# A graph kernel's backward operand made in wide pieces at another place, and its threshold ties dropped by seven segments

### Which function is being tuned?

```python
h = jnp.maximum(_layernorm(x), 0.0)
S = adj + eye
Rf = S / S.sum(axis=1, keepdims=True)
Rb = S / S.sum(axis=0)[:, None]
Xf = Xb = Xa = h
for s in range(2):
    logits = (Xa @ W1) @ W2 @ (Xa @ W3).T
    # per row: keep the largest entries until their softmax mass reaches 0.9; of equals the first are kept
    A = softmax(where(keep, logits, -inf))
    Xf, Xb, Xa = Rf @ Xf, Rb @ Xb, A @ Xa
    Z = Z + Xf @ U1[s] + Xb @ U2[s] + Xa @ U3[s]
x = x + layernorm(h + Z) * gamma + beta
# three more layers, each one product with adj
```

### What does the change do?

The loop over 26 blocks that made the backward operand is gone. `column_reciprocals` and `backward(slice(0, 13))` stand at the end of step 0, around the last two attention rows, `backward(slice(13, 26))` and the low part `u_l` behind the first logits of step 1; TensorE waits for them in block 1 of step 1 and no longer at its start. In step 1, ties at the threshold are counted in 7 segments of 512 columns (before: 26 of 128), each of which is dropped or kept as a whole by its own least value; up to eight more are taken out by `match_replace`, and more than eight now raise the flag, which is written at the end of that chain.

```diff
+PARTS = 7
+PARTW = 512
...
                 else:
-                    ts(equal[:, :], cand[:, :], col["t"], None, ALU.is_equal)
-                    v.drain()
+                    ts(equal[:, 0:8 * nseg], cand[:, :], col["t"], None, ALU.is_equal)
+                    v.drain()
+                    v.tensor_reduce(tied[:, :], equal[:, :].rearrange("p (g k) -> p g k", g=PARTS), AX.X, ALU.add)
                     v.tensor_tensor(col["unres"], col["unres"], col["g2"], ALU.max)
-                    v.tensor_reduce(tied[:, :], equal[:, :].rearrange("p (g k) -> p g k", k=8), AX.X, ALU.add)
                     ts(col["tiny"], col["t"], HALF_ULP, None, ALU.mult)
                     v.drain()
+                    v.tensor_tensor_scan(upto[:, :], tied[:, :], tied[:, :], 0.0, ALU.add, ALU.max)
+                    v.drain()
+                    v.tensor_tensor(col["extra"], upto[:, PARTS - 1:PARTS], col["m"], ALU.subtract)
+                    v.drain()
+                    v.scalar_tensor_tensor(gone[:, :], upto[:, :], col["extra"], tied[:, :], ALU.is_le, ALU.mult,
+                                           accum_out=col["whole"])
+                    ts(least[:, :], upto[:, :], col["extra"], None, ALU.is_le)
+                    v.drain()
+                    v.tensor_tensor(col["extra"], col["extra"], col["whole"], ALU.subtract)
+                    v.scalar_tensor_tensor(least[:, :], least[:, :], col["tiny"], col["t"].broadcast_to([P, PARTS]),
+                                           ALU.mult, ALU.add)
+                    v.drain()
+                    ts(col["g"], col["extra"], 8.5, None, ALU.is_gt)
+                    ts(needles[:, :], count8[:, :], col["extra"], col["t"], ALU.is_lt, ALU.mult)
+                    v.drain()
+                    v.tensor_tensor(col["unres"], col["unres"], col["g"], ALU.max)
+                    v.drain()
                     ts(flag[:, 0:1], col["unres"], 8192.0, None, ALU.mult)
-                    v.tensor_tensor_scan(upto[:, :], tied[:, :], tied[:, :], 0.0, ALU.add, ALU.max)
                     v.drain().then_inc(flag_ready, 1)
-                    v.tensor_tensor(col["extra"], upto[:, nseg - 1:nseg], col["m"], ALU.subtract)
-                    v.drain()
-                    ts(gone[:, :], upto[:, :], col["extra"], None, ALU.is_le)
...
-                    v.scalar_tensor_tensor(needles[:, :], needles[:, :], col["t"], less_one[:, :], ALU.mult, ALU.add)
-                    v.drain()
...
-                    nseg = SEG[1]
-                    segw = NP // nseg
-                    for g in range(nseg):
-                        seg = slice(g * segw, (g + 1) * segw)
+                    for g in range(PARTS):
+                        seg = slice(g * PARTW, min((g + 1) * PARTW, NP))
                         v.scalar_tensor_tensor(win[:, seg], e[:, seg], least[:, g:g + 1], e[:, seg],
                                                ALU.is_ge, ALU.mult)
...
+            def column_reciprocals():
+
+                v.wait_ge(col_done, 2 * T)
+                v.reduce_sum(colsum[:, :], csum, AX.X)
+                v.reciprocal(rstd[:, :], rrs[:, :])
...
+            def backward(part):
+
+                k = part.stop - part.start
+                both = pb32[:, 0:k * D].rearrange("p (t c) -> p t c", t=k)
+                v.tensor_tensor(both, fbh[:, part, 0:D], fbl[:, part, 0:D], ALU.add)
+                v.drain()
+                v.tensor_tensor(both, both, rstd[:, part, None].broadcast_to([P, k, D]), ALU.mult)
+                v.drain()
+                v.tensor_copy(fbh[:, part, D:2 * D], both)
+                v.drain()
+                v.tensor_tensor(fbl[:, part, D:2 * D], both, fbh[:, part, D:2 * D], ALU.subtract)
+                v.drain()
+
             for s in range(STEPS):
-                if s == 1:
-
-                    v.wait_ge(col_done, 2 * T)
-                    v.reduce_sum(colsum[:, :], csum, AX.X)
...
-                    with v.Fori(0, T) as i:
-                        one = bass.ds(i, 1)
-                        v.tensor_tensor(stage[:, 0, 0:D], fbh[:, i, 0:D], fbl[:, i, 0:D], ALU.add)
-                        v.drain()
-                        ts(fbh[:, i, D:2 * D], stage[:, 0, 0:D], rstd[:, one], None, ALU.mult)
-                        v.drain()
-                        v.scalar_tensor_tensor(fbl[:, i, D:2 * D], stage[:, 0, 0:D], rstd[:, one],
-                                               fbh[:, i, D:2 * D], ALU.mult, ALU.subtract)
-                        v.drain()
-                    v.drain().then_inc(fb_made, 1)
-                    v.wait_ge(u_hi, 1)
-                    v.scalar_tensor_tensor(u_l[:, :, :].rearrange("p a c -> p (a c)"), ust, SCALE_U,
...
                 take_logits(s, 0, 0)
+                if s == 1:
+                    backward(slice(HALF, T))
+                    v.drain().then_inc(fb_made, 1)
+                    v.wait_ge(u_hi, 1)
+                    v.scalar_tensor_tensor(u_l[:, :, :].rearrange("p a c -> p (a c)"), ust, SCALE_U,
...
                 if s == 0:
+                    column_reciprocals()
                     take_attention(0, T - 2)
+                    v.wait_ge(wt_ready, WG * (T - 1))
+                    backward(slice(0, HALF))
                     take_attention(0, T - 1)
...
                 pe.wait_ge(prj_taken, 3 * NLC * (s + 1))
                 if s == 0:
                     pe.wait_ge(m0_lo, 1)
-                else:
-                    pe.wait_ge(fb_made, 1)
-                    pe.wait_ge(u_lo, 1)
...
+                    if s == 1 and isinstance(f, int) and f == 1:
+                        pe.wait_ge(fb_made, 1)
+                        pe.wait_ge(u_lo, 1)
```

More of the change, by code:

```diff
@@ L145, in graph_kernel @@
         rest = sb("rest", [P, max(SEG) * 8])
[L146 to L150, removed]
+        equal = sb("equal", [P, PARTS * 32], F16)
+        tied = sb("tied", [P, PARTS])
+        upto = sb("upto", [P, PARTS])
+        gone = sb("gone", [P, PARTS])
+        least = sb("least", [P, PARTS])
         count8 = sb("count8", [P, 8])
         needles = sb("needles", [P, 8])
-        less_one = sb("less_one", [P, 8])
         mf = sb("mf", [P, 2])
@@ L464, in _ @@
             pool.memset(pen[:, :], 0.0)
+            pool.memset(equal[:, :], 0.0)
             pool.memset(minus_one[:, :], -1.0)
@@ L1022, in find_threshold @@
                     ts(col["tiny"], col["t"], HALF_ULP, None, ALU.mult)
                     v.drain()
-                    ts(flag[:, 0:1], col["unres"], 8192.0, None, ALU.mult)
                     v.tensor_tensor_scan(upto[:, :], tied[:, :], tied[:, :], 0.0, ALU.add, ALU.max)
-                    v.drain().then_inc(flag_ready, 1)
-                    v.tensor_tensor(col["extra"], upto[:, nseg - 1:nseg], col["m"], ALU.subtract)
                     v.drain()
-                    ts(gone[:, :], upto[:, :], col["extra"], None, ALU.is_le)
+                    v.tensor_tensor(col["extra"], upto[:, PARTS - 1:PARTS], col["m"], ALU.subtract)
@@ L1030, in find_threshold @@
                     v.drain()
-                    v.scalar_tensor_tensor(least[:, :], gone[:, :], col["tiny"], col["t"].broadcast_to([P, nseg]),
-                                           ALU.mult, ALU.add)
-                    v.tensor_tensor(gone[:, :], gone[:, :], upto[:, :], ALU.mult)
-                    v.drain()
-                    v.tensor_reduce(col["whole"], gone[:, :], AX.X, ALU.max)
+                    v.scalar_tensor_tensor(gone[:, :], upto[:, :], col["extra"], tied[:, :], ALU.is_le, ALU.mult,
+                                           accum_out=col["whole"])
@@ L1036, in find_threshold @@
+                    ts(least[:, :], upto[:, :], col["extra"], None, ALU.is_le)
                     v.drain()
                     v.tensor_tensor(col["extra"], col["extra"], col["whole"], ALU.subtract)
+                    v.scalar_tensor_tensor(least[:, :], least[:, :], col["tiny"], col["t"].broadcast_to([P, PARTS]),
+                                           ALU.mult, ALU.add)
                     v.drain()
-                    ts(needles[:, :], count8[:, :], col["extra"], None, ALU.is_lt)
+                    ts(col["g"], col["extra"], 8.5, None, ALU.is_gt)
@@ L1040, in find_threshold @@
+                    ts(needles[:, :], count8[:, :], col["extra"], col["t"], ALU.is_lt, ALU.mult)
                     v.drain()
-                    ts(less_one[:, :], needles[:, :], 1.0, None, ALU.subtract)
+                    v.tensor_tensor(col["unres"], col["unres"], col["g"], ALU.max)
                     v.drain()
-                    v.scalar_tensor_tensor(needles[:, :], needles[:, :], col["t"], less_one[:, :], ALU.mult, ALU.add)
-                    v.drain()
+                    ts(flag[:, 0:1], col["unres"], 8192.0, None, ALU.mult)
@@ L1046, in keep @@
+                    v.drain().then_inc(flag_ready, 1)
             def keep(s, odd):
@@ L1127, in take_z @@
                                        ALU.mult, ALU.add).then_inc(y_made, 1)
```

(39 more changed lines are left out.)

### Where does the old version spend its time?

How to read it: one execution, slowest core, us unless ns; L and a number is a source line. 1 busy time by engine, 2 the same in 40 slices (tenths; PEclk the granted TensorE clock), 3 DMA queues, 4 the chain that set the end, 5 groups by cost and what they waited for, 6 DMA issues and landing times.

```text
span 3469.0 us, 61950 instructions
## 1 busy us (share of the span) xinstructions
PE 2716.7 (78%) x19762; PEld 1979.0 (57%) x19762; DVE 2470.9 (71%) x6454; ACT 1867.8 (54%) x1823; POOL 533.5 (15%) x1210
## 2 busy tenths in 40 slices
PE   0667888888873628988888888889229999899899
PEld 0345666666662215555555555555228888788788
DVE  4477777777774468888888888886367777677555
ACT  1567777777761367766676677673012222333333
POOL 0133332323330012112211211221000000000000
PEclk9979999899996759999999999999669999999999
DMA  4123232322322002222222222223403333454565
GB/s 144 40 81 124 86 118 99 105 108 96 111 74 80 7 3 71 70 73 68 63 72 72 65 73 64 72 73 93 138 10 120 121 124 118 142 169 162 167 216 168
DMA packets 205964, 334.81 MB, mean 97 GB/s; under 512 B 93697, under 2 KB 152577, under 8 KB 205825
## 3 DMA queue, kind: packets, MB, share of 16 engines
q1 hardware_dynamic: 205824, 333.30, 29.8%
HBM read 241.24 MB, written 61.34 MB: 87 GB/s over the span
## 4 chain that ended last, share of the span: by engine, by line
issue 37%; PE 27%; DVE 13%; POOLq 9%; DVEq 6%; POOL 4%; ACT 1%; DMA 1%; SPq 1%; ACTq 0%
PE acc L1501 3%; PE acc L1502 3%; PE acc L1503 3%; PE acc_z L1501 3%; PE acc_z L1502 3%; PE acc_z L1503 3%; DVEq L1068 3%; DVE cand L978 3%; POOL wide L503 3%; POOLq L524 2%; DVE late L972 1%; DVE pb L972 1%; DVE a_l L801 1%; PE acc L1506 1%; PE acc L1507 1%
## 5 line engine op out<-in xcount | busy, mean ns | idle before, releaser
L1501 PE MATMUL acc<-m0h,a_h 128*128 128x257 f16 (+1 forms) x1352 | 377.9, 280 | 122.9 <-DVE m0l L1236 121.5
L635 ACT ACTIVATE pt<-acc 128x512 f16<-128x512 f32 (+1 forms) x416 | 225.8, 543 | 354.7 <-PE acc L1432 208.0
L1455 PE MATMUL acc_p<-m0h,pt 128*128 128x257 f16 x1352 | 378.8, 280 | 0.5 <-ACTq L647 0.5
L1457 PE MATMUL acc_p<-m0h,pt 128*128 128x257 f16 x1352 | 376.3, 278 | 0.0
L1503 PE MATMUL acc<-m0h,a_l 128*128 128x257 f16 (+1 forms) x1352 | 376.1, 278 | 0.0
L1502 PE MATMUL acc<-m0l,a_h 128*128 128x256 f16 x1352 | 375.2, 278 | 0.0
L1456 PE MATMUL acc_p<-m0l,pt 128*128 128x256 f16 x1352 | 374.4, 277 | 0.0
L1501 PE MATMUL acc<-wide,a_h 128*128 128x512 f16 (+1 forms) x1014 | 366.9, 362 | 8.2 <-DVE wide L1299 8.2
L1502 PE MATMUL acc<-wide,a_h 128*128 128x512 f16 (+1 forms) x1014 | 365.6, 361 | 0.0
L1503 PE MATMUL acc<-wide,a_l 128*128 128x512 f16 (+1 forms) x1014 | 362.7, 358 | 0.0
L681 ACT ACTIVATE dump<-e,minus_one 128x3327 f16<-128x3327 f32 x104 | 319.1, 3068 | 5.9 <-issue 1.9
(11 more groups left out here) (318 smaller groups left out, 6820.0 us busy)
## 6 DMA issues: line engine op xcount, KB each, us to landing
a<-adj_t SPq DMA_DIRECT2D x104, 832.0 KB, 4.5
e<-adj_t SPq DMA_DIRECT2D x52, 832.0 KB, 4.5
da_h<-a_h SPq DMA_DIRECT2D x52, 416.0 KB, 2.5
da_l<-a_l SPq DMA_DIRECT2D x52, 416.0 KB, 3.2
a_h<-da_h SPq DMA_DIRECT2D x52, 416.0 KB, 3.3
a_l<-da_l SPq DMA_DIRECT2D x52, 416.0 KB, 3.9
a<-adj_n SPq DMA_DIRECT2D x26, 832.0 KB, 4.6
e<-adj_n SPq DMA_DIRECT2D x26, 832.0 KB, 4.7
```

The lines of the kernel that those rows point to most:

```text
L635: act.activation(pt[:, half, 4 * g:4 * g + blocks(g), :].rearrange("p t c -> p (t c)"), wt[g % 2][:, 0:w], ACT.Copy, scale=SCALE_P).then_i ...
L1455: mm(acc_p[:, 0:D + 1], ph, m0h[:, kt, 0:D + 1], start=kt == 0, stop=False)
L1457: last = mm(acc_p[:, 0:D + 1], pl, m0h[:, kt, 0:D + 1], start=False, stop=kt == T - 1)
L1501: mm(acc[:, 0:width], wh, mh, start=(pass_no > 1 and kt == 0), stop=False)
```

### How fast was the old version?

| what | value |
|---|---|
| time, median of 3 | 3469.14 us (3465.13 to 3471.85) |
| the profiled execution | 3471.13 us, its span 3469.0 us |
| granted TensorE clock, mean | 0.91 |
| PE busy | 2716.7 us, 78% |
| DVE (VectorE) busy | 2470.9 us, 71% |
| ACT (ScalarE) busy | 1867.8 us, 54% |
| POOL (GpSimd) busy | 533.5 us, 15% |
| stretch 1075 to 1135 us: PE busy, DVE busy | 1.04 us, 35.99 us |
| stretch 1238 to 2430 us: PE busy, DVE busy | 1013.03 us, 979.17 us |

### Did it help?

| | before | after |
|---|---|---|
| time, median of 4 | 3469.52 us | 3378.78 us |
| lowest to highest | 3465.13 to 3471.85 us | 3377.13 to 3379.66 us |
| span of the profiled execution | 3469.0 us | 3376.1 us |
| VectorE busy | 2470.9 us | 2397.8 us |

A forecast was written before the change was run, and what follows sets the result against it. VectorE was taken to bound the time between the steps, and TensorE's round the rows of step 1: 3469 - 53 - 30 = 3386 us. Predicted was 3385 us, range 3362 to 3412.

The forecast's parts named there:

- Between the steps about 53 us come back: Between the steps TensorE idles 54.6 us while VectorE makes the backward operand; moving that work returns about 53 us.
- Each half fits into its wait: Four passes, at most 14.8 us, fit VectorE's 16.48 us attention wait; the other half, some 18, the 32.09 us GpSimd wait.
- VectorE saves about 3 us in a block, but a block can't become shorter than TensorE's round, so 13 pairs of blocks give about 30 us and not 78: Step 1's 26 rows: seven segments save VectorE about 3 us each; TensorE limits a pair's gain to about 2.5.
- TensorE's round runs through `take_s`: In step 1, TensorE's round passes through take_s, and a later row can't be shorter than that round.
- Later flags don't matter: In step 1, flags come later in VectorE's order, but well ahead of their use; no time was reckoned for it.
- More than eight equals in a segment could send a block to the exact path, 155 us: Step 1, strongest way to slower: a flagged row takes 42 passes, 155 us, making about 3540 us; slower had chance 0.04.

### Why was the prediction right?

The main cause is that VectorE worked alone between the two steps: it made the backward operand in 26 turns while TensorE and ScalarE had their first transposed blocks ready and waited. With this work in wide instructions inside waits that VectorE had anyway, the first blocks are taken 54.7 us earlier, and with that part alone the kernel took 3414.7 us in place of 3466.1. The second cause are step 1's blocks: those of up to 47.8 us, every second one in VectorE's loop, fell to the 44.49 that the others already took; with the seven segments alone the kernel took 3438.24 us in place of 3466.1.

- *Between the steps about 53 us come back.* Right: 54.7 less 1.9. The 1.9 were not foreseen: a GpSimd instruction was held up behind VectorE's pass for `u_l`, 2.17 us in place of 0.20. With all of the wide instructions put between the steps the blocks were taken 24.4 us later, and the kernel took 3402.66 us, so the place is worth about 24 us, and the wide form with `u_l`'s move about 30.
- *Each half fits into its wait.* Right: the first had 0.49 us of its 16.48 to spare, the second left 15.35 of 32.09. The first half's four passes cost 14.7 us, where four of 3.7, 14.8, were reckoned.
- *VectorE saves about 3 us in a block, but a block can't become shorter than TensorE's round, so 13 pairs of blocks give about 30 us and not 78.* Right in the mechanism: with a further pass of 3.61 us left out of each block's work on VectorE, the blocks stayed at 44.49 us. The size was some 8 us too small, 32.5 us up to the last exponentials and 5.6 in the last blocks, and that it came so near is in part luck, for two errors went against each other. Not 13 pairs had a longer block but nine, one for each turn of VectorE's loop, which takes 4.96 us where the other block has 1.60; these gave 3.0 us each, 27.1 in all, where 2.5 a pair were reckoned. The other 11 us came from the first and last blocks, which the sum had only as shares of pairs; there VectorE's work counts by itself (with the further pass left out the second block fell from 40.03 to 36.29 us).
- *TensorE's round runs through `take_s`*, the step in which VectorE empties the accumulator that TensorE's next adjacency product needs. This was wrong as the sole reason. With 0.76 us taken out ahead of `take_s` the blocks stayed at 44.49 us, and TensorE waited longer for `pt`, the turned attention entries that ScalarE writes for it. With `pt` made earlier that wait was gone and the kernel took 3368.38 us, but the blocks still took 44.36; the trace puts this down to `take_s` and to the granted clock behind TensorE's wait for it, 0.92 in place of 0.96, which no run changed by itself. The paths end almost together. The forecast took its size from blocks that already waited for TensorE, and so did not hang on which path it was.
- *Later flags don't matter.* Right. TensorE sums the flags, and VectorE reads the sum; from 1790 to 2330 us TensorE's waits in the changed kernel's trace are for `take_s` (44.0 us in 12), for `pt` (14.5 in 11) and once, 0.6 us, for VectorE's kept entries, none for a flag.
- *More than eight equals in a segment could send a block to the exact path, 155 us.* It did not come: no block of the changed kernel's trace is that much longer.

The two parts alone gave 51.4 and 27.9 us, 11 less than both together; 5.8 of that is a loop of a later layer, the same in all kernels, that ran slower with the segments alone, and the rest is within the intervals.

### What carries over to other kernels?

Look for the stretch in which one engine works while the others have their input and wait: there its work counts in full, and moved into a wait of the same engine elsewhere it counts next to nothing (here 1.9 us, by way of an engine that it held up), as long as it fits by the widths in the trace. In a pipelined loop whose turns alternate between two lengths, the shorter one, if it already ends in a wait for another engine, is the bound for the gain; reckon with it and not with the work saved, and count the longer turns in the trace. Before shortening that bound too, check each input that the waited-for engine waits for in the same turn: a path that ends 0.1 us earlier takes over at once.

### What did the runs show of the hardware that was not expected?

A GpSimd instruction of 0.20 us took 2.17 when it began inside a VectorE pass with two SBUF inputs, and ended with that pass; with the segments alone, where no such pass ran at that time, it took 0.20. The page "SBUF — State Buffer" of the Trainium skill says, in the section "SBUF: two separate sides", that the two engines share a port pair which one instruction holds to its end; this trace agrees, by 2.17 against 0.20 us.

The same loop of 26 turns on VectorE, with the same instructions, took 0.54 us a turn in the changed kernel and 0.77 in two of its variants, 14.0 against 19.8 us in all. What differed is the code ahead of it; why the turn is longer was not tried and stays open. It is enough to hide or feign 0.17% of this kernel's time.

VectorE's gap between a block's flag and the next logits was 4.96 us where its loop of two blocks turned and 1.60 in the middle of it, in the kernel before; behind the loop it was 1.62 for the same kind of block. What fills it the traces don't show.

The conversion of 3328 columns from 32 to 16 bits into strided rows (L1150) took 3.62 us, as long as the passes with two inputs.
